# Causal attention of 2048 tokens: the third chunk of queries in groups of 512 instead of 256

### Which function is being tuned?

```python
q = (x @ wq + bq).reshape(Bb, T, H, hd).transpose(0, 2, 1, 3)   # H = 16, hd = 8
...
att = jnp.einsum('bhqd,bhkd->bhqk', q, k) * hd ** (-0.5)
causal = jnp.tril(jnp.ones((T, T), bool))
att = jnp.where(causal, att, -jnp.inf)
att = jax.nn.softmax(att, axis=-1)
y = jnp.einsum('bhqk,bhkd->bhqd', att, v).transpose(0, 2, 1, 3).reshape(Bb, T, C)
return y @ wo + bo
```

### What does the change do?

Of the four chunks, chunk 2 was in half groups as chunk 3 is; now it is in whole groups, as chunks 0 and 1 are. The mixing layer has an order of its own and stays.

```diff
-CAUSAL_ORDER = [(c, n) for c, n in enumerate((TPC, TPC, 2, 2)) for _ in range(QUADS * TPC // n)]
+CAUSAL_ORDER = [(c, n) for c, n in enumerate((TPC, TPC, TPC, 2)) for _ in range(QUADS * TPC // n)]
```

### What did one profiled run look like?

The page is one execution under the profiler, slowest core; times in us unless marked ns, Lnnn a source line. Parts: engine busy times, 40 slices in busy tenths (PEclk is TensorE's granted clock), DMA queues, the critical chain, the costliest instruction groups (busy, mean ns, idle before and its releaser), DMA issues. The chain is left out here.

```text
span 3238.3 us, 71722 instructions
## 1 busy us (share of the span) xinstructions
PE 2679.9 (83%) x28144; PEld 1190.4 (37%) x28144; DVE 2563.1 (79%) x3323; ACT 2269.2 (70%) x4360; POOL 573.6 (18%) x1101
## 2 busy tenths in 40 slices
PE   4479999699699995659999999389996996799976
PEld 3332332587323323412222222223332785333325
DVE  5679996576699984679999997589994675899956
ACT  1148898377378984449999999168885675588965
POOL 3143100344221001100000000132100443321001
PEclk8679999799699997869999999689998898799987
DMA  1070000211600001330000000420001212400011
GB/s 32 1 160 25 12 10 9 77 50 37 137 18 14 10 10 44 72 61 8 10 9 8 10 8 9 125 54 15 12 10 42 63 47 69 93 17 13 9 37 27
DMA packets 105437, 119.05 MB, mean 37 GB/s; under 512 B 15062, under 2 KB 83212, under 8 KB 105100
## 3 DMA queue, kind: packets, MB, share of 16 engines
q1 hardware_dynamic: 96460, 96.63, 11.3%
q0 software_dynamic: 4480, 13.90, 2.1%
q10 hardware_dynamic: 4160, 3.93, 0.7%
HBM read 70.31 MB, written 43.78 MB: 35 GB/s over the span
## 5 line engine op out<-in xcount | busy, mean ns | idle before, releaser
L1212 ACT ACTIVATE h_probsf<-h_ps_scoresf 128x512 f32<-128x512 f32 (+3 forms) x1216 | 603.6, 552 | 144.3 <-PE h_ps_scoresf L1162 131.7
L1212 ACT ACTIVATE h_probsg<-h_ps_scoresg 128x512 f32<-128x512 f32 (+3 forms) x1216 | 603.7, 552 | 143.8 <-PE h_ps_scoresg L1162 131.2
L1212 ACT ACTIVATE h_probsb<-h_ps_scoresb 128x512 f32<-128x512 f32 x1024 | 556.3, 596 | 93.3 <-PE h_ps_scoresb L1162 83.2
L1184 PE MATMUL h_ps_valuesf<-h_probsf,v_all 128*9 128x256 f32 (+2 forms) x4608 | 350.1, 376 | 27.2 <-POOL h_probsf L1278 20.1
L1184 PE MATMUL h_ps_valuesg<-h_probsg,v_all 128*9 128x256 f32 (+2 forms) x4608 | 350.0, 376 | 26.0 <-POOL h_probsg L1278 18.5
L1184 PE MATMUL h_ps_valuesb<-h_probsb,v_all 128*9 128x256 f32 x4096 | 318.3, 383 | 9.4 <-ACT h_drainedb L1219 5.0
L1236 DVE TENSOR_REDUCE h_maxima_0b<-h_ps_scanb 128x2 f32<-128x1024 f32 x256 | 292.7, 1216 | 30.0 <-PE h_ps_scanb L1124 30.0
L1236 DVE TENSOR_REDUCE h_maxima_2b<-h_ps_scanb 128x2 f32<-128x1024 f32 x256 | 292.7, 1216 | 6.5 <-PE h_ps_scanb L1124 6.5
L1236 DVE TENSOR_REDUCE h_maxima_0f<-h_ps_scanf 128x2 f32<-128x1024 f32 x224 | 259.2, 1218 | 21.8 <-PE h_ps_scanf L1124 21.6
L1236 DVE TENSOR_REDUCE h_maxima_0g<-h_ps_scang 128x2 f32<-128x1024 f32 x224 | 259.2, 1218 | 20.9 <-PE h_ps_scang L1124 20.5
L1124 PE MATMUL h_ps_scang<-k_stack,q_stack 48*128 48x512 bf16 (+3 forms) x1280 | 218.0, 363 | 36.5 <-issue 9.6
(11 more groups left out here) (405 smaller groups left out, 4331.1 us busy)
## 6 DMA issues: line engine op xcount, KB each, us to landing
q_stack<-combine_weights SPq DMA_DIRECT2D x64, 256.0 KB, 3.2
q_stack<-in_L_ffn_e_w SPq DMA_DIRECT2D x24, 256.0 KB, 2.9
q_stack<-q_parts SPq DMA_DIRECT2D x20, 256.0 KB, 5.5
k_stack<-k_parts SPq DMA_DIRECT2D x20, 256.0 KB, 8.7
attended<-h_drainedf SPq DMA_DIRECT2D x16, 256.0 KB, 2.3
attended<-h_drainedf SPq DMA_DIRECT2D x32, 128.0 KB, 1.9
attended<-h_drainedb SPq DMA_DIRECT2D x32, 128.0 KB, 1.9
attended<-h_drainedg SPq DMA_DIRECT2D x16, 256.0 KB, 2.2
```

The costliest lines, as they stand in the source:

```text
L1184: last = nc.tensor.matmul(ps_values[32 * j:32 * j + VD, low:high], m.v_all[:, kb, QUAD * quad + j, :], probs[:, (u + j % banks) % RING_P, ...
L1212: nc.scalar.activation(by_head(probs[:, of % RING_P, :], of), by_head(ps_scores[:, of % RING_S, :], of), ACT.Exp, scale=SOFTMAX_SCALE).the ...
```

### How fast was the old version?

| | before |
|---|---|
| median of 3 runs | 3231.88 us (3230.47 to 3236.84) |
| the profiled execution's own time, its span | 3240.05 us, 3238.3 us |
| busy of the span: TensorE, VectorE, ScalarE, GpSimd | 2679.9, 2563.1, 2269.2, 573.6 us |
| exponentials of two causal layers (x1216) | 603.6 us |
| scan reductions `h_maxima_2f` of two causal layers, one kind (x160) | 185.6 us, 1219 ns each |

### Did it help?

Change in run time: +0.52%.

The changed kernel takes 3247.69 us (median of 5 runs, 3243.96 to 3251.96) against 3231.56 us; the ratio is 1.0052, with a 95% interval of 1.004 to 1.0064. It is 16 us slower where 18 us less was forecast. The profiled execution took 3251.96 us, its span is 3250.1 us.

A forecast was written before the change was run, and what follows sets the result against it. VectorE was taken to bound the causal layers: 6 to 8 us a layer saved at most, a third given back, leaving 4.5 us a layer, 18 us in all. Forecast 3214 us, range 3203 to 3229.

The forecast's parts named there:

- VectorE bounds the kernel: Attention of the four causal layers: VectorE, reducing scan pieces, sets the time, busy 93.8 us of 100 from 320 to 420.
- a tail that the change does not touch: End of a causal layer, 543 to 575: what remains after VectorE's last search is set by chunk 3 and stays.
- The saving on VectorE: Per causal layer: fewer group ends 4 to 5 us, diagonal reductions 0.5, most of a 2.39 us wait; 6 to 8 at most.
- ScalarE's work, said to fit inside its idle time: Causal layers: 16 more exponentials less 4 drains add at most 6 us a layer, inside idle time of 12 us per 100.
- The wait of 2.39 us at the limit of two groups: VectorE at 317.76, where half groups begin: whole groups lengthen the search's lead in columns, so most of the wait goes.
- Four-bank steps ... should give back a third.: Causal layers: TensorE at 95% and a probability ring holding three steps instead of six lose a third, leaving 4.5 us a layer.
- The way to a slower kernel that the prediction named: Chunk 2's first scores wait for a whole group's search, ScalarE starves, tail grows 3 us a layer: 3244 us; slower 0.08.

### Why was the prediction wrong?

Below, the search is the pass in which VectorE reduces scores to row maxima, scoring is the pass of scores, exponentials and values behind it, and the border is where scoring passes from chunk 1, in whole groups, to chunk 2. The tail is the time from the search's last reduction in a layer to the last drain.

The change was to be faster by 18 us, since VectorE, which searches the row maxima, was taken to set the time of the causal layers. It made the kernel slower by 16 us (ratio 1.0052, interval 1.004 to 1.0064).

**The main cause.** In the changed kernel another chain sets the end: the scores, exponentials and values that follow the search. In chunk 3 the first scores of each group start 12 us or more after its shifts landed, where before the change three groups of eight started theirs 0.05 us after. The change put time on this chain. In each causal layer, the stretch in which chunk 2 is scored grew from 122.5 to 125.7 us where the clock is unbroken, which makes 13 of the 16 us in four layers: 1.87 us more work on ScalarE, which has twelve instructions more, and 1.37 us more idle time. At the border to chunk 2 ScalarE waits 1.87 us where it waited 0.39, because its first scores must wait until a group of 512 queries is searched (its last reduction starts 25 us after that of chunk 1 instead of 12). With about 4.6 us of that group's search left out, the wait was gone (0.38 us), chunk 2 was scored 1.5 us faster than in layers with the same clock, and the kernel took 3243.1 us. So the wait is about half of the 3.2 us. With only the first quad of chunk 2 in a whole group the kernel took 3244.1 us, against 3232.7 of the kernel before beside it: 11 of the 16 us (7 to 15 by the interval) come with the group at the border. That kernel does not price the wait by itself, as its search too was held up, by 5.99 us at the limit of two groups, and its tail stayed at 25 us.

**A part of the border's wait lies in the planned order.** The class `Plan` fixes the order of TensorE's instructions beforehand and counts 4.2 us (`SHIFT`) from the negation of the shifts to the first scores that may use them. In the trace the last move of this whole group's shifts landed 2.4 us after the negation, and TensorE came to the scores 2.2 us later without any idle time before them. Scores placed sooner could have made the wait shorter; no run tried it.

**The clock adds to it.** TensorE's granted clock fell for a short while in some layers: in the first layer the windows from 320 to 330 have TensorE busy 4.42 and 4.21 us of 5, and from 325 to 335 the clock is 0.85 and 0.81; before, it stayed at 1.00. The windows of the kernel after:

```profile
320.00:325.00 5.00, 4.42 (x58) 1.19 (x50) 4.61 (x6) 2.75 (x10) 2.81 (x10) 1.00 0.01 2
325.00:330.00 5.00, 4.21 (x36) 0.89 (x32) 5.00 (x5) 4.03 (x8) 0.00 (x0) 0.85 0.14 52
330.00:335.00 5.00, 5.00 (x49) 0.89 (x48) 4.26 (x5) 3.93 (x8) 0.00 (x0) 0.81 0.02 3
```

A layer with a fall scores chunk 2 in 127.0 instead of 125.7 us. With the first quad of chunk 2 halved and the others whole, so that a half group's scores run out while a whole group is searched, ScalarE waited 4.01 us, the clock fell to 0.58 of full speed over 5 us, and the kernel took 3260.5 us. The wait is not needed for a fall, and does not always bring one. With the border's wait gone (0.38 us) chunk 2 had a fall in all four layers. In the second layer of the changed kernel the same two windows have TensorE busy for the same 4.42 and 4.21 us, and the clock stayed at 1.00:

```profile
984.17:989.17 5.00, 4.42 (x58) 1.18 (x50) 4.61 (x6) 2.75 (x10) 2.81 (x10) 1.00 0.02 4
989.17:994.17 5.00, 4.21 (x42) 1.10 (x34) 5.00 (x6) 4.46 (x9) 0.00 (x0) 1.00 0.14 52
```

Nor did it fall at the border before the change, where TensorE was less busy:

```profile
315.00:320.00 5.00, 4.05 (x54) 1.22 (x47) 2.08 (x5) 3.51 (x12) 2.21 (x8) 1.00 0.00 2
```

The Trainium skill, "TensorE: Matmul & The Clock Gate", in the section "A second HAM failure mode: psum-queue depth-cycling", tells of a kernel in which short idle times between groups of matmuls make the clock swing between its two levels. This trace agrees in so far as TensorE's idle times ahead of the fall in the first layer were short, 0.26 us at the longest; the second layer and the kernel before had such short idle times too, and no fall. What decides between them is not shown.

**The failed step: "VectorE bounds the kernel", and a tail that the change does not touch.** Up to the change the reading held: in chunk 3 scores waited for the search. The saving on VectorE came too, and was larger than forecast: the search of chunk 2 took 99.1 to 100.4 us instead of 108.8, 8 to 10 us less where 6 to 8 were expected at most. But it only took the search further ahead. The tail was 24 to 25 us before and 35 to 38 us after, and so took back all of it and more. With four search pieces (about 4.6 us of VectorE) left out of the second whole group, the search of chunk 2 took 94.4 us in a layer at full clock and chunk 2 was still scored in 125.7 us; the kernel took 3248.95 us, and VectorE waited 8.12 us in chunk 3 instead of 3.73. Before the change the two chains were close: where the scores of chunk 3 did not wait for the search, they started only 1.2 to 4.8 us after their shifts had landed. The saving would have had to come off both chains.

**ScalarE's work, said to fit inside its idle time.** The size was within the estimate (1.87 us a layer, forecast at most 6; the forecast took the mean time of a whole exponential for each of the twelve, while the columns stay the same). The reading was not: the stretch grew by this work and by the wait together, though ScalarE is busy only 87% of it. ScalarE's idle time there is short waits for scores, bank after bank: one quad inside of chunk 2, away from the border, took 27.08 us as a whole group and 26.72 as two halves, with 23.83 and 23.34 us of ScalarE's work. TensorE was busy 25.77 and 25.29 us of it, 0.48 us more as well, and 94% of chunk 2 in both kernels, although its columns are the same. No run parts these two, so that ScalarE's work is the cause of this half is argued, not shown.

**The wait of 2.39 us at the limit of two groups.** VectorE stood there because the search was two groups ahead. It was on the path, as the prediction had it: with the kernel before allowed three groups ahead the time was 3204.4 us, 28 us less. The step that failed is that whole groups would give this. They removed the wait there and brought one of 3.73 us in chunk 3, and put the border's wait on the other chain.

**"Four-bank steps ... should give back a third."** The ring was no cost: with sixteen banks instead of twelve it took 3249.3 us, the same.

**The way to a slower kernel that the prediction named** (the first scores of chunk 2 starve, the tail grows by 3 us a layer, 3244 us) is what happened in place, and the time is near; it was given a chance of 0.08. The size is in part luck: ScalarE's wait grew by 1.5 us a layer, the rest of the 3.2 us came from elsewhere, and the tail as measured grew by 11 us and more, since the search also ended sooner. The trace of before had the means to rank it higher: half a group was found at 300.6, the scores reached chunk 2 at 318, and a whole group, whose second half was found at 315, could not be ready before about 320, when its shifts have been moved.

What stays open: summed over the four layers of the two profiles, chunk 2 was scored 14.1 us slower (504.1 against 490.0 us), and chunk 3 took the same (566.3 against 566.4). The rest of the 16 us is within what single profiles differ by: where and how often the clock falls changes from layer to layer. In the changed kernel a fall costs 1.3 us in chunk 2, and chunk 3 takes 140.8 us without one and 141.8 to 142.9 with one or two; before, every layer had at least one in chunk 3, none in chunk 2. Of the 28 us that the larger lead gains, 17.6 lie in chunks 2 and 3 by the table; how it gains them was not taken apart. The changed kernel with the larger lead was not run, so whether whole groups would pay there is not known.

### What carries over to other kernels?

Where two chains share an engine and one feeds the other, read the distance between their ends at the end of the stage, and whether the consumer's first instructions of each unit start right when the producer's result has landed: they say which chain is late, and a saving on the other only widens the distance. Before making a unit of work larger, look at the border where the consumer passes from small units to the first large one: the producer must finish the whole of it while the consumer still has a small one to work on. Where the order is planned by a model, compare the model's latencies with the trace when the size of the units changes. A limit on the lead that counts units changes its meaning with their size; try the limit by itself first.

### What was not expected of the hardware?

TensorE's clock went to its lower level for a part of the time from 325 to 335 (0.85 and 0.81 over 5 us each) after windows in which TensorE had been busy 4.42 and 4.21 us of 5, beside a wait of 1.87 us on ScalarE. That was in one causal layer, and not in the three others of the same profile, whose stretches have a clock of 1.00 and agree within 0.1 us; in the second layer TensorE was busy for the same 4.42 and 4.21 us. The kernel with the longer ring, with the same border, had falls in chunk 2 in three layers of four.
